# Making the transposed 0/1 incidence with a bf16 DMA transpose instead of four TensorE transposes per graph

## The chip, the cores and the metric

The kernel runs on one core of a Trainium2 chip. A core has TensorE (PE, matrix products into PSUM), VectorE (DVE), ScalarE (ACT), GpSimd (POOL) and SyncE (SP, which here only issues DMAs). The metric is the device time of one execution in microseconds (us). The kernel before took 457.49 us, the median of 3 runs from 456.07 to 458.85.

## The reference

Thirty-two graphs of 256 nodes go through two layers. Only the first layer is a hypergraph convolution, and both layers need the 0/1 pattern of the graph's adjacency. Cut to what matters, for one graph:

```python
H   = (adj != 0)                        # 256 x 256, the incidence
w   = adj[0]                            # hyperedge weights
Dn  = 1 / (H @ w)                       # per node
Be  = 1 / H.sum(axis=0)                 # per hyperedge
conv(x, W, b) = Dn * (H @ (Be * (H.T @ (x @ W.T)))) + b
h   = layer_norm(relu(conv(x, W1, b1)), gamma, beta)
x   = norm(x + conv(h, W2, b2) + x)     # L0 with its residuals
A   = max(H, eye); d = A.sum(-1) ** -0.5
out = norm(x + tanh((d * A * d) @ (x @ W) + b))
```

The transposed incidence is needed because TensorE contracts over partitions: `S = H B^-1 H^T` is made from `H^T`, and so are the row counts.

## The kernel before, in words

Each engine runs its own stream through "slots" (`run_slots`): slots -4 to 5 are written out, the next ones are a loop of four slots, and the last ones are written out again. In slot t an engine works on several graphs at once, each at another stage, and a graph moves through all stages in about seven slots. The order inside a slot is written by hand and every engine keeps it: a wait on a semaphore holds up everything behind it on that engine.

The stages that matter here, for a graph g = t+3 in the others' slot t:

- SP (`load_adj`, `load_x`): loads adjacency, two small vectors (`wd_t`) and x of graph t+4 into one of four buffers, and stores the output of graph t-4.
- DVE L548: `Hb = (adj != 0)` in bf16, semaphore `v_h`; two buffers.
- PE L721: four 128x128 transposes of `Hb` with a bf16 identity into PSUM bank 1 (`psHT`), semaphore `p_ht`. PE's slot number is ahead of the others' by two, so this is written for g = t+1 there. In PE's order it stands between the y product (L705, `hw` times `Shi`) and the transposes of `v` (L729), which wait for ACT's relu (`a_relu0`, L395).
- ACT L400: two copies from PSUM to `HT` in fp32r; each also sums its row (`cnt`). It stands on ACT after the relu L395 and before the copies of `v` transposed (`vhi`, L406 and L410).
- POOL L341 to L345 and L283 to L288: `Be`, its high and low part, `HBlo`; ACT L420: `HBhi`.
- PE L783: the S product, from `HT`, `HBhi` and `HBlo`, at the end of PE's slot.

Products are made as pairs of high and low parts in fp32r, which is why DVE and POOL have many "minus the high part" steps: `vlo` (L518, L526) from `vhi`, `xdlo` (L594) from `xdhi`, `hwlo` (L320, on POOL). The helper `product` records all its matmuls at L637.

Of the kernel before, what the change touches and what calls it, by code (L numbers as in the profile page):

```python
# [38 lines left out]
def bass_resnorm_graph_layers(nc, x, adj, W1, b1, gamma, beta, W2, b2, W, b, out):  # L39
# [34 lines left out]
    def loaded(g, j):  # L74

        return (g - j) * 4 + 16

    ctx = ExitStack()
    with ctx:
# [3 lines left out]
        def sem(name):  # L83
            return ctx.enter_context(nc.semaphore(name))


        ident_bf = sb("ident_bf", [P, P], BF16)
        ident = sb("ident", [P, P])
# [20 lines left out]
        wd_t = sb("wd_t", [P, 4, 2, CT])  # L109
        Hb = sb("Hb", [P, 2, CT, C], BF16)  # L110
        HT = sb("HT", [P, 4, CT, C], F32R)
# [43 lines left out]
        S_BANK, U_BANK, Z_BANK = (2, 3), 1, 6  # L155
        Y_BANK, A_BANK, W_BANK, HT_BANK = 5, 4, 7, 1
        G_BANK, B_BANK = (4, 5), 6
        psHT = ps[:, HT_BANK, 0:C].bitcast(BF16)

# [3 lines left out]
        s_x = [sem(f"x_in{j}") for j in range(4)]  # L163
        s_wd = [sem(f"wd_in{j}") for j in range(4)]
        s_out = [sem(f"out_stored{j}") for j in range(2)]
        s_id0, s_id = sem("ident_zeroed"), sem("consts_made")
# [4 lines left out]

        p_ht, p_s, p_u, p_r0, p_r1 = (
            sem(n) for n in ("ht_in_psum", "s_in_psum", "u_in_psum", "r_in_psum0", "r_in_psum1"))
        p_v0, p_v1, p_w, p_y, p_z = (
# [32 lines left out]
        @block.sync  # L207
        def _(sp):
            def load_adj(g, j):
                sp.dma_start(adj_t[:, j], adj[g].rearrange("(t p) c -> p t c", p=P)).then_inc(s_adj[j], 16)  # L210

            def load_x(g, j):
                sp.dma_start(wd_t[:, j, 0], adj[g, 0].rearrange("(t p) -> p t", p=P),
                             allow_slow_non_contiguous=True).then_inc(s_wd[j], 16)
                sp.dma_start(wd_t[:, j, 1], diag_of(g), allow_slow_non_contiguous=True).then_inc(s_wd[j], 16)
                sp.dma_start(x_t[:, j], x[g].rearrange("(t p) c -> p t c", p=P)).then_inc(s_x[j], 16)

            def diag_of(g):
                flat = adj[g].rearrange("a b -> (a b)")

                return bass.AP(tensor=flat.tensor, offset=flat.offset, ap=[[C + 1, P], [(C + 1) * P, CT]])

            def row(vec, n, copies=1):

                return bass.AP(tensor=vec.tensor, offset=vec.offset, ap=[[0, P]] + [[0, copies]] * (copies > 1) + [[1, n]])

            def load_w1_w2():
                sp.dma_start(W1n, W1.rearrange("(t p) d -> p t d", p=P)).then_inc(s_w1, 16)
                sp.dma_start(W2n, W2.rearrange("(t p) d -> p t d", p=P)).then_inc(s_w2, 16)
                sp.dma_start(gamma_b, row(gamma, DH)).then_inc(s_w2, 16)  # L230
                sp.dma_start(beta_b, row(beta, DH)).then_inc(s_w2, 16)

            def load_rest():
                sp.dma_start(b1_b[:], row(b1, DH)).then_inc(s_wb, 16)
                sp.dma_start(b2_b[:], row(b2, D, CT)).then_inc(s_wb, 16)
                sp.dma_start(bL_b[:], row(b, D)).then_inc(s_wb, 16)
                sp.dma_start(Wn[:], W.rearrange("(t p) d -> p t d", p=P)).then_inc(s_wb, 16)

            def slot(t, k):
                once(t, -2, load_w1_w2)  # L240
                once(t, -1, load_rest)
                if live(t, 4):
                    g, j = t + 4, k
                    if live(g, -4):
                        sp.wait_ge(v_h, g - 3)
                    load_adj(g, j)
                if live(t, 4):
                    g, j = t + 4, k
                    if live(g, -4):
                        sp.wait_ge(v_xb, g - 3)  # L250
                    load_x(g, j)
                if live(t, -4):
                    g, j2 = t - 4, k % 2
                    sp.wait_ge(a_o, g + 1)
                    sp.dma_start(out[g].rearrange("(t p) c -> p t c", p=P), out_t[:, j2]).then_inc(s_out[j2], 16)

            run_slots(sp, slot)
            for j in range(2):
                sp.wait_ge(s_out[j], 16 * NG // 2)

        @block.gpsimd
        def _(pool):
# [13 lines left out]
            pool.wait_ge(s_id, 9)  # L276
            nc.gpsimd.tensor_copy(ident_bf[:], ident[:]).then_inc(s_id, 1)

# [71 lines left out]
        def _(act):  # L350
# [13 lines left out]
            def slot(t, k):  # L364
# [31 lines left out]
                if live(t, 3):  # L396
                    g, j, j2 = t + 3, (k + 3) % 4, (k + 1) % 2
                    act.wait_ge(p_ht, g + 1)
                    for e in range(CT):
                        last = nc.scalar.activation(HT[:, j, e], psHT[:, e * C:(e + 1) * C], ACT.Copy,  # L400
                                                    accum_out=cnt[:, j2, e:e + 1])
                    last.then_inc(a_ht, 1)
# [44 lines left out]
        def _(dve):  # L447
# [17 lines left out]
            def centre_g():  # L465
# [5 lines left out]
                for o in range(DT):  # L471
                    nc.vector.tensor_scalar(Gn[:, o], Gn[:, o], g_mean[:, o:o + 1], None, ALU.subtract).then_inc(g_c, 1)
                dve.wait_ge(s_id, 10)
                for o in range(DT):
# [11 lines left out]
            def slot(t, k):  # L486
# [56 lines left out]
                if live(t, 3):  # L543
                    g, j, j2 = t + 3, (k + 3) % 4, (k + 1) % 2
                    dve.wait_ge(s_adj[j], loaded(g, j))
                    if live(t, 0):
                        dve.wait_ge(v_bnv0, t + 1)
                    nc.vector.tensor_scalar(Hb[:, j2], adj_t[:, j], 0.0, None, ALU.not_equal).then_inc(v_h, 1)  # L548
                if live(t, 0):
# [81 lines left out]
        def _(pe):  # L631
# [13 lines left out]
            def wait_constants():  # L645
                pe.wait_ge(s_id, 10)

# [29 lines left out]
            def slot(t, k):  # L677
# [31 lines left out]
                once(t, -1, wait_constants)  # L709
                if live(t, 1):  # L710
                    g, j2 = t + 1, (k + 1) % 2
                    pe.wait_ge(v_h, g + 1)
                    if live(g, -2):
                        pe.wait_ge(v_z1, g - 1)
                    elif live(g, -2):
                        pe.wait_ge(v_u, g - 1)
                    elif live(g, -1):
                        pe.wait_ge(a_ht, g)
                    for e in range(CT):
                        for c in range(CT):  # L720
                            last = nc.tensor.transpose(psHT[:, e * C + c * P:e * C + (c + 1) * P],  # L721
                                                       Hb[:, j2, c, e * P:(e + 1) * P], ident_bf[:])
                    last.then_inc(p_ht, 1)
                if live(t, -1):
# [24 lines left out]
                if live(t, 0):  # L749
                    g, j, j2 = t, k, k % 2  # L750
                    pe.wait_ge(g_x, g + 1)
                    pe.wait_ge(v_s, g + 1)
                    if live(g, 1):
                        pe.wait_ge(a_ht, g + 2)
                    elif live(g, -1):
                        pe.wait_ge(v_z1, g)
                    elif live(g, -1):
                        pe.wait_ge(v_u, g)
                    for d in range(DT):
# [53 lines left out]
```

## Time and profile before

| | |
|---|---|
| median of 3 runs | 457.49 us |
| span of the profiled execution | 457.3 us |
| PE busy | 425.9 us (93%) |
| DVE busy | 415.6 us (91%) |
| POOL busy | 380.6 us (83%) |
| ACT busy | 327.1 us (72%) |
| DMA queue of SP, share of 16 engines | 21.8% |

The profile is one execution. Busy time is averaged over a ramp of some 40 us, 28 graphs in a steady rhythm, and an end of some 45 us, so what the steady part is bound by has to be read from windows of one graph each. The profile lists each instruction with its start, its duration, and what ended the idle time of its engine before it.

### The profile page before, as it was taken

Reading aid. Unit: us, or ns where it says so; the run is one execution under the profiler, and the core shown is the slowest. Engines: PE = TensorE matmul, PEld = TensorE weight load, DVE = VectorE, ACT = ScalarE, POOL = GpSimd, SP = SyncE. Lnnn points to the kernel's source line nnn. Section 1 sums busy time; section 2 is a strip of 40 time slices with the busy share of each in tenths; the row PEclk is TensorE's granted clock in tenths of the full one; section 3 lists DMA queues with packets and bytes.
Section 4 is the critical chain, followed back from the end, with each engine's and each line's share of the span. In section 5 each row is a group of like instructions: output and inputs, shape, how many; then the busy total and the mean of one; then the engine's idle time right before and its main releaser. Section 6 shows DMA issues by size and latency. Waiting matters only on the chain.

```text
span 457.3 us, 9843 instructions
## 1 busy us (share of the span) xinstructions
PE 425.9 (93%) x3220; PEld 404.8 (89%) x3220; DVE 415.6 (91%) x1072; ACT 327.1 (72%) x709; POOL 380.6 (83%) x719
## 2 busy tenths in 40 slices
PE   2689999999999999999999999999999999999742
PEld 2678999999999999999999999999999999999741
DVE  1878999999999999999999999999999999999741
ACT  3456667777787777777787778777787778776542
POOL 4547789999989899999989899999989999986533
PEclk9899999999999999999999999999999999999965
DMA  7711111222221122222221122222221121000002
GB/s 219 206 44 32 29 40 47 70 70 70 72 69 38 33 69 69 69 69 69 69 51 41 47 69 69 69 69 69 69 48 36 57 70 47 26 23 25 23 24 69
DMA packets 45465, 28.04 MB, mean 61 GB/s; under 512 B 19072, under 2 KB 44800, under 8 KB 45440
## 3 DMA queue, kind: packets, MB, share of 16 engines
q1 hardware_dynamic: 45440, 27.73, 21.8%
q8 instruction: 13, 0.21, 0.2%
q14 instruction: 12, 0.10, 0.1%
HBM read 19.33 MB, written 8.39 MB: 61 GB/s over the span
## 4 chain that ended last, share of the span: by engine, by line
PE 90%; DVE 4%; DMA 2%; SPq 1%; POOL 1%; ACT 1%; issue 1%; ACTq 0%; POOLq 0%
PE ps L637 82%; PE ps L729 3%; PE ps L736 3%; DMA x<-in_L_gnn_beta_dram 2%; PE ps L721 1%; DVE y L497 1%; DVE bn_y L512 0%; DVE vlo L526 0%; DVE xdlo L594 0%; PE ps L662 0%; POOL rs_o L335 0%; DVE th L453 0%; POOL res L328 0%; DVE out_t L453 0%; DVE Hb L548 0%
## 5 line engine op out<-in xcount | busy, mean ns | idle before, releaser
L320 POOL TENSOR_TENSOR hwlo<-hw,hwhi 128x512 fp32r<-128x512 f32 x32 | 45.3, 1417 | 10.9 <-ACT hwhi L374 10.9
L328 POOL TENSOR_TENSOR res<-x,th 128x512 f32<-128x512 f32 x32 | 41.5, 1298 | 8.4 <-ACT th L382 8.4
L440 ACT ACTIVATE x<-y,nb_y,rs_y 128x256 f32<-128x256 f32 x64 | 35.0, 594 | 18.0 <-POOL nb_y L298 17.9
L594 DVE SCALAR_TENSOR_TENSOR xdlo<-x,sc,xdhi 128x256 fp32r<-128x256 f32 x64 | 44.0, 728 | 2.0 <-ACT xdhi L369 2.0
L324 POOL TENSOR_TENSOR xlo<-x_t,xhi 128x512 fp32r<-128x512 f32 x32 | 44.1, 1379 | 0.0
L386 ACT ACTIVATE v<-z 128x512 f32<-128x512 f32 x32 | 20.3, 633 | 31.0 <-DVE z L602 31.0
L637 PE MATMUL ps<-Ghi,vhi 128*128 128x256 f32 x256 | 40.7, 281 | 1.4 <-DVE vlo L526 1.3
L637 PE MATMUL ps<-W1hi,uhi 128*128 128x512 f32 x128 | 40.2, 395 | 0.9 <-DVE ulo L566 0.9
L637 PE MATMUL ps<-Ghi,vlo 128*128 128x256 f32 x256 | 40.8, 282 | 0.0
L637 PE MATMUL ps<-Glo,vhi 128*128 128x256 f32 x256 | 40.8, 282 | 0.0
L637 PE MATMUL ps<-W1lo,uhi 128*128 128x512 f32 x128 | 40.3, 397 | 0.0
L637 PE MATMUL ps<-W1hi,ulo 128*128 128x512 f32 x128 | 40.2, 396 | 0.0
L433 ACT ACTIVATE out_t<-res,nb_o,rs_o 128x256 f32<-128x256 f32 x64 | 35.0, 598 | 4.5 <-POOL nb_o L337 4.3
L637 PEld LDWEIGHTS ps<-Ghi,vhi 128*128 128x128 f32 x256 | 34.7, 189 | 2.0 <-DVE vlo L526 1.2
L400 ACT ACTIVATE HT<-ps 128x256 fp32r<-128x256 bf16 x64 | 23.9, 380 | 17.4 <-PE ps L721 17.4
L288 POOL TENSOR_TENSOR HBlo<-HT,Belo 128x512 fp32r<-128x512 f32 x32 | 33.6, 1051 | 2.5
L637 PEld LDWEIGHTS ps<-Glo,vhi 128*128 128x128 f32 x256 | 34.9, 188 | 0.0
L637 PEld LDWEIGHTS ps<-Ghi,vlo 128*128 128x128 f32 x256 | 34.8, 188 | 0.0
L637 PE MATMUL ps<-HBhi,HT 128*128 128x258 f32 x128 | 26.5, 289 | 6.6 <-POOL HBlo L288 4.0
L426 ACT CAST uhi<-ps 128x512 fp32r<-128x512 f32 x32 | 18.8, 586 | 19.3 <-PE ps L637 19.3
L308 POOL TENSOR_TENSOR sc<-sc_in,half_pow 128x4 f32<-128x4 f32 x32 | 32.4, 1013 | 0.0
L637 PE MATMUL ps<-HT,xdhi 128*128 128x256 f32 x128 | 26.2, 287 | 6.6 <-DVE xdlo L594 6.6
(120 smaller groups left out, 1577.6 us busy)
## 6 DMA issues: line engine op xcount, KB each, us to landing
adj_t<-in_adj_dram SPq DMA_DIRECT2D x32, 256.0 KB, 3.6
x_t<-in_x_dram SPq DMA_DIRECT2D x32, 256.0 KB, 3.0
out_dram<-out_t SPq DMA_DIRECT2D x32, 256.0 KB, 3.0
wd_t<-in_adj_dram SPq DMA_DIRECT2D x64, 1.0 KB, 2.0
z<-in_L_gnn_W_dram SPq DMA_DIRECT2D x2, 512.0 KB, 5.7
b_b<-in_L_gnn_b_dram SPq DMA_DIRECT2D x2, 256.0 KB, 5.3
x<-in_L_gnn_gamma_dram SPq DMA_DIRECT2D x1, 256.0 KB, 5.9
x<-in_L_gnn_beta_dram SPq DMA_DIRECT2D x1, 256.0 KB, 6.9
```

The lines of the kernel that those rows point to most:

```text
L288: nc.gpsimd.tensor_tensor(HBlo[:, j2, :, 0:C], HT[:, j].bitcast(F32), Belo[:, j2].unsqueeze(2).to_broadcast([P, CT, C]), ALU.mult).then_in ...
L308: nc.gpsimd.tensor_tensor(sc[:, j], sc_in[:, j2], half_pow[:], ALU.pow).then_inc(g_sc, 1)
L320: nc.gpsimd.tensor_tensor(hwlo[:, j2], hw[:, j2], hwhi[:, j2].bitcast(F32), ALU.subtract).then_inc(g_w, 1)
L324: nc.gpsimd.tensor_tensor(xlo[:, j2], x_t[:, j], xhi[:, j2].bitcast(F32), ALU.subtract).then_inc(g_x, 1)
L328: nc.gpsimd.tensor_tensor(res[:, j2], x1[:, j], th[:, j2], ALU.add).then_inc(g_res, 1)
L386: nc.scalar.activation(v[:, j2, 1], z[:, j2, 1], ACT.Relu).then_inc(a_relu1, 1)
L400: last = nc.scalar.activation(HT[:, j, e], psHT[:, e * C:(e + 1) * C], ACT.Copy, accum_out=cnt[:, j2, e:e + 1])
L426: nc.scalar.copy(uhi[:, j2].rearrange("p t c -> p (t c)"), ps[:, U_BANK]).then_inc(a_u, 1)
L433: last = nc.scalar.activation(out_t[:, j2, c], res[:, j2, c], ACT.Identity, bias=nb_o[:, j2, c:c + 1], scale=rs_o[:, j2, c:c + 1])
L440: last = nc.scalar.activation(x1[:, j, c], y[:, j2, c], ACT.Identity, bias=nb_y[:, j2, c:c + 1], scale=rs_y[:, j2, c:c + 1])
L594: last = nc.vector.scalar_tensor_tensor(xdlo[:, j2, c], x1[:, j, c], sc[:, j, 2 + c:3 + c], xdhi[:, j2, c].bitcast(F32), ALU.mult, ALU.sub ...
L637: last = nc.tensor.matmul(out_ap, left(q), right(q), start=(n == 0), stop=(n == total - 1))
```

## The change

The four PE transposes, their PSUM tile, the bf16 identity and the semaphore `p_ht` are gone. SP issues one DMA transpose per graph instead (`turn_h`), from `Hb` to a new bf16 buffer `HTb` in SBUF. ACT makes `HT` from `HTb`, and waits for the DMA's semaphore `s_ht` instead of PE. DVE writes `Hb` in another layout (column block first), so that one transpose with 128x512 elements covers the graph, and waits for the transpose of two graphs earlier before it overwrites the buffer. The loads are split into `load_wd` and `load_x`, and in the loop the adjacency load now waits for the `Hb` of this slot.

```diff
+            def turn_h(g, j2):
+                sp.dma_start_transpose(HTb[:, j2].rearrange("p t (u c) -> p (t u) c", c=P),
+                                       Hb[:, j2].rearrange("p t u c -> p (t u c)")).then_inc(s_ht[j2], 16)
...
                     g, j = t + 4, k
-                    if live(g, -4):
+                    if not isinstance(t, int):
+                        sp.wait_ge(v_h, t + 4)
+                    elif live(g, -4):
                         sp.wait_ge(v_h, g - 3)
                     load_adj(g, j)
...
                         sp.wait_ge(v_xb, g - 3)
+                    load_wd(g, j)
+                    if not isinstance(t, int):
+                        sp.wait_ge(a_ht, t + 2)
                     load_x(g, j)
+                if live(t, 3):
+                    g, j2 = t + 3, (k + 1) % 2
+                    if isinstance(t, int):
+                        sp.wait_ge(v_h, g + 1)
+                        if live(g, -2):
+                            sp.wait_ge(a_ht, g - 1)
+                    turn_h(g, j2)
...
-                    act.wait_ge(p_ht, g + 1)
+                    act.wait_ge(s_ht[j2], turned(g, j2))
                     for e in range(CT):
-                        last = nc.scalar.activation(HT[:, j, e], psHT[:, e * C:(e + 1) * C], ACT.Copy,
+                        last = nc.scalar.activation(HT[:, j, e], HTb[:, j2, e], ACT.Copy,
...
-                    nc.vector.tensor_scalar(Hb[:, j2], adj_t[:, j], 0.0, None, ALU.not_equal).then_inc(v_h, 1)
+                    if live(g, -2):
+                        dve.wait_ge(s_ht[j2], turned(g - 2, j2))
+                    nc.vector.tensor_scalar(Hb[:, j2].rearrange("p e t c -> p t e c"),
+                                            adj_t[:, j].rearrange("p t (e c) -> p t e c", c=P), 0.0, None,
+                                            ALU.not_equal).then_inc(v_h, 1)
...
-                    pe.wait_ge(v_h, g + 1)
...
-                    for e in range(CT):
-                        for c in range(CT):
-                            last = nc.tensor.transpose(psHT[:, e * C + c * P:e * C + (c + 1) * P],
-                                                       Hb[:, j2, c, e * P:(e + 1) * P], ident_bf[:])
-                    last.then_inc(p_ht, 1)
```

SP, one slot of the loop, before. `ISA` is a wait of its own, `h_ready` is `v_h`, `xb_ready` is `v_xb`, `out_ready` is `a_o`:

```order
L210 ISA [waits h_ready]
L210 DMA adj_t<-in_adj_dram 128x2x256
L213 DMA wd_t<-in_adj_dram 128x2x1 [waits xb_ready]
L215 DMA wd_t<-in_adj_dram 128x2x1
L216 DMA x_t<-in_x_dram 128x2x256
L254 REGISTER_ALU
L255 ISA [waits out_ready]
L255 DMA out_dram<-out_t 128x2x256
```

SP, the same slot, now. `ht_ready` is `a_ht`:

```order
L214 ISA [waits h_ready]
L214 DMA adj_t<-in_adj_dram 128x2x256
L217 DMA wd_t<-in_adj_dram 128x2x1 [waits xb_ready]
L219 DMA wd_t<-in_adj_dram 128x2x1
L266 REGISTER_ALU
L222 DMA x_t<-in_x_dram 128x2x256 [waits ht_ready]
L247 DMA_TRANSPOSE HTb<-Hb 128x4x128
L277 REGISTER_ALU
L278 ISA [waits out_ready]
L278 DMA out_dram<-out_t 128x2x256
```

The transpose stands fifth in the slot, behind four loads; the first wait of the slot is now for the `Hb` that it turns.

PE, the end of the y product and the start of the transposes of `v` in the loop, before:

```order
L637 MATMUL ps<-hwhi,Slo 128x256 x2
L712 REGISTER_ALU
L721 MATMUL ps<-ident_bf,Hb 128x128 [waits z_biased1,h_ready]
L721 MATMUL ps<-ident_bf,Hb 128x128 x3
L729 MATMUL ps<-ident,v 128x128 [waits relu_done0]
L729 MATMUL ps<-ident,v 128x128 x3
```

And now:

```order
L663 MATMUL ps<-hwhi,Slo 128x256 x2
L741 MATMUL ps<-ident,v 128x128 [waits relu_done0]
L741 MATMUL ps<-ident,v 128x128 x3
L748 MATMUL ps<-ident,v 128x128 x4
L663 MATMUL ps<-Whi,zhi 128x256 [waits z_lo]
```

The transposes of `v` follow the y product directly.

SP, the start of the program, now; before, the rows were the same without the transpose:

```order
L214 DMA adj_t<-in_adj_dram 128x2x256
L217 DMA wd_t<-in_adj_dram 128x2x1
L219 DMA wd_t<-in_adj_dram 128x2x1
L222 DMA x_t<-in_x_dram 128x2x256
L247 DMA_TRANSPOSE HTb<-Hb 128x4x128 [waits h_ready]
L234 DMA z<-in_L_gnn_W_dram 128x4x256
```

The loads of the weights (L234 and on) stand behind the first transpose and its wait.

## Rows read from the trace of the kernel before

**Rows 1.** Windows, one graph each: us, busy (count) PE PEld DVE ACT POOL, clock, DMA.

```profile
193.15:206.07 12.92, 12.92 (x103) 12.37 (x102) 12.90 (x31) 10.16 (x24) 11.80 (x22) 1.00 0.22 61
206.07:218.99 12.92, 12.92 (x103) 12.36 (x102) 12.55 (x38) 10.01 (x24) 12.09 (x22) 1.00 0.24 61
...
sum 361.76, PE 361.76 PEld 346.23 DVE 355.80 ACT 279.86 POOL 331.31; mean PE 12.92 PEld 12.37 DVE 12.71 ACT 9.99 POOL 11.83
```

**Rows 2.** The page: the chain that ended last, by line.

```profile
PE ps L637 82%; PE ps L729 3%; PE ps L736 3%; DMA x<-in_L_gnn_beta_dram 2%; PE ps L721 1%; DVE y L497 1%; DVE bn_y L512 0%; DVE vlo L526 0%; DVE xdlo L594 0%; PE ps L662 0%; POOL rs_o L335 0%; DVE th L453 0%; POOL res L328 0%; DVE out_t L453 0%; DVE Hb L548 0%
```

**Rows 3.** Timeline of PE: start, us, engine, line, operation, tiles, count.

```profile
204.81 0.40 PE L721 MATMUL ps<-ident_bf,Hb 128*128 128x128 bf16 x4
205.04 0.60 PE L729 MATMUL ps<-ident,v 128*128 128x128 f32 x4
```

**Rows 4.** Timeline of ACT; in brackets, idle time before and its releaser.

```profile
204.16 0.63 ACT L395 ACTIVATE v<-z 128x512 f32<-128x512 f32 x1
...
205.25 0.38 ACT L400 ACTIVATE HT<-ps 128x256 fp32r<-128x256 bf16 x1 [0.46 <-PE ps L721]
...
218.18 0.38 ACT L400 ACTIVATE HT<-ps 128x256 fp32r<-128x256 bf16 x1 [0.56 <-PE ps L721]
```

**Rows 5.** Timeline of DVE, the incidence.

```profile
209.57 0.42 DVE L548 TENSOR_SCALAR Hb<-adj_t 128x512 bf16<-128x512 f32 x1
```

**Rows 6.** Timeline of SP's DMA issues in one slot.

```profile
209.67 0.37 SPq L213 DMA_DIRECT2D wd_t<-in_adj_dram  x1
210.14 0.42 SPq L215 DMA_DIRECT2D wd_t<-in_adj_dram  x1
210.66 0.42 SPq L216 DMA_DIRECT2D x_t<-in_x_dram  x1
211.33 0.40 SPq L255 DMA_DIRECT2D out_dram<-out_t  x1
```

**Rows 7.** The page: DMA queue, then issues (count, KB each, us to landing).

```profile
q1 hardware_dynamic: 45440, 27.73, 21.8%
...
x_t<-in_x_dram SPq DMA_DIRECT2D x32, 256.0 KB, 3.0
...
wd_t<-in_adj_dram SPq DMA_DIRECT2D x64, 1.0 KB, 2.0
```

**Rows 8.** Timeline of DVE and POOL in two graphs that follow each other.

```profile
200.25 1.96 DVE L594 SCALAR_TENSOR_TENSOR xdlo<-x,sc,xdhi 128x256 fp32r<-128x256 f32 x2
...
200.63 1.30 POOL L320 TENSOR_TENSOR hwlo<-hw,hwhi 128x512 fp32r<-128x512 f32 x1 [0.24 <-ACT hwhi L374]
...
213.19 0.87 DVE L594 SCALAR_TENSOR_TENSOR xdlo<-x,sc,xdhi 128x256 fp32r<-128x256 f32 x2
...
213.67 1.56 POOL L320 TENSOR_TENSOR hwlo<-hw,hwhi 128x512 fp32r<-128x512 f32 x1
```

**Rows 9.** Groups by line: op, tiles, shapes, count, busy us, mean ns, idle.

```profile
L626 DVE BATCH_NORM_STATS2 bn_v<-v 128x6 f32<-128x512 f32 x32 | 21.1, 659 | 0.0
L414 ACT CAST xhi<-x_t 128x512 fp32r<-128x512 f32 x32 | 20.8, 649 | 0.3 <-DMA x_t<-in_x_dram 0.3
...
L426 ACT CAST uhi<-ps 128x512 fp32r<-128x512 f32 x32 | 18.8, 586 | 19.3 <-PE ps L637 19.3
```

**Rows 10.** Timeline of the ramp, several engines.

```profile
4.77 0.38 ACT L400 ACTIVATE HT<-ps 128x256 fp32r<-128x256 bf16 x1 [2.74 <-PE ps L721]
4.81 0.47 SPq L228 DMA_DIRECT2D z<-in_L_gnn_W_dram  x1
...
11.44 0.69 DVE L607 TENSOR_TENSOR Slo<-ps,Shi 128x512 fp32r<-128x512 f32 x1 [0.19 <-ACT Shi L378]
...
12.18 0.15 DVE L506 SCALAR_TENSOR_TENSOR sc_in<-wd_t,ps 128x2 f32<-128x2 f32 x1
...
13.27 0.69 DVE L453 SCALAR_TENSOR_TENSOR th<-z,x 128x512 f32<-128x512 f32 x1 [0.95 <-DMA x<-in_L_gnn_beta_dram]
...
18.86 0.90 PE L637 MATMUL ps<-W1hi,uhi 128*128 128x512 f32 x2 [0.87 <-DVE ulo L566]
```

More of the change, by code:

```diff
@@ L76, in loaded, with turned @@
         return (g - j) * 4 + 16
+    def turned(g, j2):
+        return (g - j2) * 8 + 16
     ctx = ExitStack()
@@ L84, in sem @@
             return ctx.enter_context(nc.semaphore(name))
-        ident_bf = sb("ident_bf", [P, P], BF16)
         ident = sb("ident", [P, P])
@@ L109, in bass_resnorm_graph_layers @@
         wd_t = sb("wd_t", [P, 4, 2, CT])
-        Hb = sb("Hb", [P, 2, CT, C], BF16)
+        Hb = sb("Hb", [P, 2, CT, CT, P], BF16)
+        HTb = sb("HTb", [P, 2, CT, C], BF16)
         HT = sb("HT", [P, 4, CT, C], F32R)
@@ L155, in bass_resnorm_graph_layers @@
         S_BANK, U_BANK, Z_BANK = (2, 3), 1, 6
-        Y_BANK, A_BANK, W_BANK, HT_BANK = 5, 4, 7, 1
+        Y_BANK, A_BANK, W_BANK = 5, 4, 7
         G_BANK, B_BANK = (4, 5), 6
-        psHT = ps[:, HT_BANK, 0:C].bitcast(BF16)
         s_w1, s_w2, s_wb = sem("w1_in"), sem("w2_gamma_beta_in"), sem("w_and_biases_in")
@@ L164, in bass_resnorm_graph_layers @@
         s_wd = [sem(f"wd_in{j}") for j in range(4)]
+        s_ht = [sem(f"ht_turned{j}") for j in range(2)]
         s_out = [sem(f"out_stored{j}") for j in range(2)]
@@ L170, in bass_resnorm_graph_layers @@
         ww_hi, ww_lo = sem("w_weights_hi"), sem("w_weights_lo")
-        p_ht, p_s, p_u, p_r0, p_r1 = (
-            sem(n) for n in ("ht_in_psum", "s_in_psum", "u_in_psum", "r_in_psum0", "r_in_psum1"))
+        p_s, p_u, p_r0, p_r1 = (
+            sem(n) for n in ("s_in_psum", "u_in_psum", "r_in_psum0", "r_in_psum1"))
         p_v0, p_v1, p_w, p_y, p_z = (
@@ L210, in load_adj, with load_wd @@
                 sp.dma_start(adj_t[:, j], adj[g].rearrange("(t p) c -> p t c", p=P)).then_inc(s_adj[j], 16)
-            def load_x(g, j):
+            def load_wd(g, j):
                 sp.dma_start(wd_t[:, j, 0], adj[g, 0].rearrange("(t p) -> p t", p=P),
@@ L215, in load_x @@
                 sp.dma_start(wd_t[:, j, 1], diag_of(g), allow_slow_non_contiguous=True).then_inc(s_wd[j], 16)
+            def load_x(g, j):
                 sp.dma_start(x_t[:, j], x[g].rearrange("(t p) c -> p t c", p=P)).then_inc(s_x[j], 16)
@@ L276, in _ @@
             pool.wait_ge(s_id, 9)
-            nc.gpsimd.tensor_copy(ident_bf[:], ident[:]).then_inc(s_id, 1)
             def slot(t, k):
@@ L472, in centre_g @@
                     nc.vector.tensor_scalar(Gn[:, o], Gn[:, o], g_mean[:, o:o + 1], None, ALU.subtract).then_inc(g_c, 1)
-                dve.wait_ge(s_id, 10)
+                dve.wait_ge(s_id, 9)
                 for o in range(DT):
@@ L645, in wait_constants @@
             def wait_constants():
-                pe.wait_ge(s_id, 10)
+                pe.wait_ge(s_id, 9)
             def transpose_w1():
@@ L709, in slot @@
                 once(t, -1, wait_constants)
-                if live(t, 1):
-                    g, j2 = t + 1, (k + 1) % 2
-                    pe.wait_ge(v_h, g + 1)
[L713 to L718, printed above, removed]
-                    for e in range(CT):
-                        for c in range(CT):
-                            last = nc.tensor.transpose(psHT[:, e * C + c * P:e * C + (c + 1) * P],
-                                                       Hb[:, j2, c, e * P:(e + 1) * P], ident_bf[:])
-                    last.then_inc(p_ht, 1)
                 if live(t, -1):
@@ L752, in slot @@
                     pe.wait_ge(v_s, g + 1)
-                    if live(g, 1):
-                        pe.wait_ge(a_ht, g + 2)
-                    elif live(g, -1):
+                    if live(g, -1):
                         pe.wait_ge(v_z1, g)
-                    elif live(g, -1):
-                        pe.wait_ge(v_u, g)
                     for d in range(DT):
```

## The prediction

> **What bounds the kernel now.** I read the windows of one graph first, because the page's shares mix ramp, rhythm and end. There are 28 such windows, 12.92 us each, from 51 to 413 us; two and their sum are shown [rows 1]. PE is busy for the whole of each at full granted clock (361.76 of 361.76 us). VectorE is next: 12.90 us busy in one graph and 12.55 in the following, in turns. So PE sets the rhythm, but VectorE has only 0.02 and 0.37 us to spare. The chain that ended last says the same [rows 2]: nearly all of it is PE's matmuls, and the transposes in question are 1% of it. What they cost PE is therefore gained, as far as VectorE and the new path of the incidence keep up.
>
> Why VectorE alternates: in one graph `xdlo` (L594, two instructions) takes 1.96 us, in the next 0.87 [rows 8]. In the long case the POOL step L320 started 0.38 us after the first of the pair, and the pair ended only after it; in the short case POOL started behind both and was itself slower (1.56 against 1.30). One of the two has to stand aside. Without that stall of 1.09 us VectorE needs (12.90 + 12.55 - 1.09) / 2 = 12.18 us a graph.
>
> **PE's gain, the transposes.** The four begin at 204.81 and the next instruction's work at 205.04 [rows 3]: 0.23 us a graph, though one row's duration is 0.40, since matmuls overlap. Over 28 graphs in rhythm: 28 x 0.23 = **6.4 us**. The ends of this term are 0 (if PE then only waits there) and 6.4; I take 6.4, since nothing in the graph's other half holds PE back today.
>
> **VectorE's Hb.** The new layout writes the same 512 elements in four runs of 128. It takes 0.42 us now [rows 5]. If the form were to cost what a plain pass over 512 columns costs, as in L626, it would be 0.66 [rows 9]. Between 0 and +0.24 us; I take 0, since runs stay contiguous on both sides. Even +0.24 leaves 12.42 us, below PE's new 12.69, as long as the stall does not come along. The wait added on VectorE is for a transpose issued two graphs earlier and costs nothing unless that is over 20 us late.
>
> **ACT's HT from SBUF.** PSUM to SBUF is 586 ns and SBUF to SBUF 649 for 512 columns [rows 9], so some +0.06 us for the two. ACT has 2.8 us a graph to spare [rows 1], and it idles 0.46 to 0.56 us right there, waiting for PE [rows 4]. Cost nothing.
>
> **The path of the incidence.** This is the step on which the forecast rests. `Hb` ends at 209.57 + 0.42 = 209.99 [rows 5]; ACT starts the `HT` of that graph at 218.18 [rows 4]. That leaves 8.19 us, filled today by waiting for PE's turn. Now SP, freed by the same `Hb`, issues adjacency, two `wd` loads and x ahead of the transpose. Issues follow each other by 0.47 to 0.67 us [rows 6], the longer step where a register is worked on between; 0.06 for the release, then 0.67 + 0.47 + 0.67 + 0.5, puts the transpose at 2.4 us. The landing may then take 8.19 - 2.4 = **5.8 us** before ACT starts later than today, and 5.55 in a rhythm of 12.69.
>
> No DMA transpose is in this trace. From below: the smallest DMA, a `wd` load, lands in 2.0 us [rows 7]. From above: the built instruction names tiles of 16 partitions by 128 columns, and a transposed tile leaves 16 elements, 32 bytes, side by side at the destination. Each run ends at one destination partition; if each is a packet of its own, 128 KB are 4,096 packets. The queue's mean packet took 21.8% x 16 x 457.3 / 45,440 = 35 ns, so 4,096 x 35 / 16 = 9.0 us, and 11.0 us with the 2.0. By bytes it is half of an x load, which lands in 3.0. The x load is issued some 0.5 us ahead on the same queue, so its end is 2.5 us after the transpose's issue; with half its data time behind it (0.5 us) I take **3.0 us** as value, nearest to the x row, which has the same number of partitions and a like size. The incidence then has 2.5 us to spare, and the new transfer is hidden. Nobody else waits: the store behind it on SP, and the adjacency now loaded a graph ahead instead of nearly two, have 12 us.
>
> The Trainium skill speaks on both sides here. "DMA: Bandwidth & Descriptors", section Specifications, wants at least 512 B for line rate, and 32-byte runs are far below; its section "Latency and other measured facts" gives a DMA transpose 261 GB/s, by which 131,072 bytes are an estimated 0.5 us of transfer. By the second the landing would be near 2.5 to 3 us, by the first nearer the upper end. No run here shows either yet.
>
> **The ramp.** The first transpose takes the weights' place in SP's order at 4.81 us [rows 10]. It lands at some 4.81 + 3.0 to 3.5 = 8.1, so the first `HT` starts 3.3 us later than its 4.77. `Slo`, which hangs on it, moves from 11.44 to 14.7; VectorE finishes the steps up to L506 by 12.33 today and then waits 0.95 us for the beta load [rows 10], which swallows that much. So gamma's products and with them the first R product at 18.86 move by 3.3 - 0.95 = **+2.4 us**. The ends: 0, if the order of VectorE hides more, and 3.6.
>
> **Sum.** 457.3 - 6.4 + 2.4 = 453.3 on the profiled execution, whose span lies 0.2 below the median of the runs: **453.5 us**. The end of the kernel has no transposes of the incidence left and is unchanged.
>
> **Rivals.**
>
> *VectorE holds the rhythm.* In the graph with the stall VectorE has 0.02 us to spare, and the relu that L729 waits for ends at 204.16 + 0.63 = 204.79 [rows 4], just when PE would now get there. If the stall keeps its place, only every second graph gains: 14 x 0.23 = 3.2, and 457.3 - 3.2 + 2.4 = 456.5; if PE's lead is lost wholly, 459.7. For it: two graphs of VectorE are 25.45 us, against 25.38 of PE. Against it: the stall is a race lost by tenths, and with PE earlier VectorE reaches L594 without waiting for PE's S product just ahead of it.
>
> *The transpose lands too late.* Slower from a landing of 5.8 us on. ACT waits in order, so `vhi`, `vlo` and the next `Hb` wait too, and a loop closes: from the start of `HT` (205.25) to the end of the next `Hb` (209.99) 4.74 us, then 2.4 to the issue, then the landing. Each us beyond the point adds 28 us; the upper bound of 11.0 gives 18.1 us a graph, 28 x 5.2 = 146 us more, some 605. For it: the bound by packets. Against: the bound by bytes, and 2.8 us of room.
>
> *The stall in every graph.* If VectorE loses the race each time, it needs 12.18 + 1.09 = 13.27 us a graph, 0.35 above today: 457.3 + 9.8 + 2.4 = 469.5. The Trainium skill ("SBUF — State Buffer", section "Who interferes with whom") has VectorE, with two SBUF inputs, and GpSimd exclude each other for a whole instruction, the first to issue winning; the trace agrees with 1.96 against 0.87 us.
>
> **How the numbers follow.** Forecast 0.50; VectorE holds the rhythm 0.22; lands too late 0.22; stall in every graph 0.06. The forecast's own range is 451.1 (no cost in the ramp) to 454.7 (3.6 there), and some 0.9 us more on either side for the spread of the runs. The whole range starts at 450 and has to reach past the second and fourth case into the third until 2 in 10 are left out: I set 480, which a landing of about 6.5 us would give. About 0.5% is what a measurement of this kernel can tell from no change, so the bounds are 455.2 and 459.8: faster 0.52 (nearly all of the forecast, a little of the second case), same 0.22, slower 0.26.
>
> **What would show it.** In the profile after: windows of 12.69 us with PE full (12.8 to 12.9 with VectorE full and PE idle before L741 would be the second case); the transpose issued some 2.4 us after `Hb` and landing in about 3 us, in the list of DMA issues; ACT not waiting for the DMA before `HT` in the rhythm; the first R product at about 21.3 instead of 18.86. The prediction is wrong if ACT's wait for the transpose appears with a microsecond or more per graph, or if `xdlo` takes 1.96 in each graph.

## The result, and the profile after

The changed kernel takes **454.41 us** (median of 20 runs, 452.45 to 457.14) where the kernel before takes 457.37 in as many runs beside it (455.38 to 459.55). The ratio is 0.9934, 95% interval 0.9916 to 0.9952: about 3.0 us faster, against 453.5 us forecast. The profiled execution has a span of 450.9 us. That is 3.5 us below the median, but not all of it is speed: in every run the span is some 1.8 us shorter than the time, and this execution took 452.71 us. It is read for its pieces, not for its total.

First the windows of one graph in the rhythm, after: us, busy (count) of PE, PEld, DVE, ACT and POOL, granted clock, DMA share and GB/s, and the sum over all 28 graphs.

```profile
191.82:204.52 12.70, 12.70 (x99) 12.21 (x98) 12.33 (x35) 10.21 (x23) 11.79 (x23) 1.00 0.29 72
...
242.59:255.29 12.70, 12.70 (x98) 12.10 (x98) 12.70 (x34) 10.19 (x23) 11.89 (x24) 1.00 0.27 72
...
sum 355.40, PE 355.40 PEld 340.82 DVE 347.28 ACT 282.13 POOL 326.95; mean PE 12.69 PEld 12.17 DVE 12.40 ACT 10.08 POOL 11.68
```

Against [rows 1] a graph takes 12.69 us instead of 12.92, and PE is still busy for the whole of it. VectorE falls from 12.71 to 12.40 on average; in four of the 28 windows (the second row is one) it is as full as PE, in the others it has 0.20 to 0.55 us to spare. In these four the pair of `xdlo` still takes some 2 us (1.98 at 97.28, 2.00 at 148.09); so it does in the first and the last window, where VectorE has less other work.

The page after: engines (busy, share, instructions), the transfers, the queue, the chain that ended last by line, and the issues (count, KB, us to landing).

```profile
PE 414.7 (92%) x3092; PEld 395.4 (88%) x3092; DVE 406.5 (90%) x1072; ACT 329.8 (73%) x709; POOL 375.3 (83%) x718
...
DMA packets 62872, 32.23 MB, mean 71 GB/s; under 512 B 36480, under 2 KB 62208, under 8 KB 62848
...
q1 hardware_dynamic: 62848, 31.93, 28.5%
...
PE ps L663 80%; PE ps L741 3%; PE ps L748 3%; DVE y L519 0%; DVE xdlo L620 0%; DVE bn_y L534 0%; POOL rs_o L357 0%; POOL res L350 0%; ACT x L462 0%; ACT xdhi L391 0%; DVE a_pre L599 0%; DVE hw L607 0%; DVE zlo L512 0%; DVE vlo L548 0%; POOL rs_y L318 0%
...
HTb<-Hb SPq DMA_TRANSPOSE x32, 3.1
```

The chain is PE as before [rows 2]; the 1% of the incidence's transposes is gone, and neither the DMA transpose nor the ACT copy behind it is among its lines. In this profile the chain is followed back to 42 us only, so it says nothing of the ramp. The new transfer lands in 3.1 us in the median, beside 3.0 for an x load, as before [rows 7]. The queue carries 62,848 packets instead of 45,440 [rows 7]: 17,408 more, 544 for each of the 32 transposes.

Two groups of the list by line after (op, tiles, shapes, count, busy us, mean ns, idle before and its releaser), and what was waited for in front of ACT's copy:

```profile
L422 ACT ACTIVATE HT<-HTb 128x256 fp32r<-128x256 bf16 x64 | 25.7, 405 | 8.1 <-DMA HTb<-Hb 8.1
...
L620 DVE SCALAR_TENSOR_TENSOR xdlo<-x,sc,xdhi 128x256 fp32r<-128x256 f32 x64 | 34.4, 577 | 2.0 <-ACT xdhi L391 2.0
```

```profile
ACT HT L422 <- DMA HTb<-Hb: 8.1, 2, 6.5
```

ACT waits for the transpose twice, 8.1 us in all, both times in the ramp. In the 28 graphs of the rhythm it never does.

Where the 3.0 us come from: the rhythm gives 361.76 - 355.40 = 6.4 us, and the medians show 3.0, so that 3.4 us are lost outside it; the experiments put 3.8 to 4.6 on the ramp.

### The profile page after: what moved, and what is told of

It is laid out like the page before. It is cut to its first block, busy times and chain, and to the rows that moved or that the text cites. A ratio compares the mean times of both kernels' runs of the same rounds, so it can differ in the third digit from the quotient of the medians.

```text
span 450.9 us, 9648 instructions
## 1 busy us (share of the span) xinstructions
PE 414.7 (92%) x3092; PEld 395.4 (88%) x3092; DVE 406.5 (90%) x1072; ACT 329.8 (73%) x709; POOL 375.3 (83%) x718
## 2 busy tenths in 40 slices
DMA packets 62872, 32.23 MB, mean 71 GB/s; under 512 B 36480, under 2 KB 62208, under 8 KB 62848
## 3 DMA queue, kind: packets, MB, share of 16 engines
q1 hardware_dynamic: 62848, 31.93, 28.5%
## 4 chain that ended last, share of the span: by engine, by line
PE 86%; DVE 2%; POOL 1%; ACT 1%; issue 0%; ACTq 0%; POOLq 0%
PE ps L663 80%; PE ps L741 3%; PE ps L748 3%; DVE y L519 0%; DVE xdlo L620 0%; DVE bn_y L534 0%; POOL rs_o L357 0%; POOL res L350 0%; ACT x L462 0%; ACT xdhi L391 0%; DVE a_pre L599 0%; DVE hw L607 0%; DVE zlo L512 0%; DVE vlo L548 0%; POOL rs_y L318 0%
## 5 line engine op out<-in xcount | busy, mean ns | idle before, releaser
L342 POOL TENSOR_TENSOR hwlo<-hw,hwhi 128x512 fp32r<-128x512 f32 x32 | 47.7, 1491 | 15.2 <-ACT hwhi L396 15.2
L346 POOL TENSOR_TENSOR xlo<-x_t,xhi 128x512 fp32r<-128x512 f32 x32 | 42.6, 1331 | 0.0
L412 ACT CAST zhi<-ps 128x512 fp32r<-128x512 f32 x32 | 18.8, 587 | 24.7 <-PE ps L663 24.4
L620 DVE SCALAR_TENSOR_TENSOR xdlo<-x,sc,xdhi 128x256 fp32r<-128x256 f32 x64 | 34.4, 577 | 2.0 <-ACT xdhi L391 2.0
L663 PEld LDWEIGHTS ps<-HBhi,HT 128*128 128x128 f32 x128 | 20.3, 194 | 15.9 <-issue 12.4
L442 ACT ACTIVATE HBhi<-HT,Behi 128x256 fp32r<-128x256 f32 x64 | 29.2, 503 | 6.8 <-POOL Behi L367 6.8
```

Source lines behind the costliest of these rows:

```text
L342: nc.gpsimd.tensor_tensor(hwlo[:, j2], hw[:, j2], hwhi[:, j2].bitcast(F32), ALU.subtract).then_inc(g_w, 1)
L346: nc.gpsimd.tensor_tensor(xlo[:, j2], x_t[:, j], xhi[:, j2].bitcast(F32), ALU.subtract).then_inc(g_x, 1)
L412: nc.scalar.copy(zhi[:, j2].rearrange("p t c -> p (t c)"), ps[:, Z_BANK]).then_inc(a_z, 1)
L442: last = nc.scalar.activation(HBhi[:, j2, e, 0:C], HT[:, j, e].bitcast(F32), ACT.Copy, scale=Behi[:, j2, e:e + 1].bitcast(F32))
L620: last = nc.vector.scalar_tensor_tensor(xdlo[:, j2, c], x1[:, j, c], sc[:, j, 2 + c:3 + c], xdhi[:, j2, c].bitcast(F32), ALU.mult, ALU.sub ...
L663: last = nc.tensor.matmul(out_ap, left(q), right(q), start=(n == 0), stop=(n == total - 1))
```

## The experiments

My theory: the gain is PE's matmul time and nothing else; the loss is the start, where the incidence of the first graphs now goes through a DMA; the transfer is hidden in the rhythm with some 2 us to spare. Against it stood that the gain comes from VectorE, whose stall at `xdlo` went away; and that the transfer costs something in each graph.

### PE's work put back, its result unused

The kernel after, with the four PE transposes in their old place. Nothing reads what they write, so they are work left over.

```diff
+                if live(t, 1):
+                    g, j2 = t + 1, (k + 1) % 2
+                    pe.wait_ge(v_h, g + 1)
...
+                    for e in range(CT):
+                        for c in range(CT):
+                            nc.tensor.transpose(psHT[:, e * C + c * P:e * C + (c + 1) * P],
+                                                Hb[:, j2, e, c], ident_bf[:])
```

> The changed kernel, with the four bf16 TensorE transposes of each graph put back at their old place as dead work: nothing reads what they write, HT still comes from the DMA transpose. Theory (the gain is TensorE's 0.23 us a graph, and the freed time is also what ended the VectorE stall at xdlo): the windows of one graph are 12.92 us again, xdlo takes 1.96 us in every second graph again, and with the longer ramp of the changed kernel the time is about 457.4 + 3 = 460 us, ratio 1.005 to 1.008. Rival (the gain comes from TensorE, ScalarE and VectorE no longer waiting for each other over Hb and HT, not from the work): windows stay near 12.69 and the ratio near 0.993.

Measured: 461.9 us, ratio 1.0082 (1.0053 to 1.0112). The chain that ended last in this kernel (start, us, what; two pieces that stand 27 graphs apart):

```profile
52.03 11.82 PE ps L666 x88
...
400.81 11.78 PE ps L666 x88
```

From the same matmul of one graph to that of the next it is (400.81 - 52.03) / 27 = 12.92 us again. So the rhythm is the kernel before's, to a hundredth, with the DMA transpose running beside it; and the time is 3.8 us above the before of these runs by the ratio, 4.6 between the medians. That loss lies outside the rhythm. And the alternation of `xdlo` is back. Timeline of DVE in this kernel (start, us, engine, line, operation):

```profile
201.20 1.92 DVE L623 SCALAR_TENSOR_TENSOR xdlo<-x,sc,xdhi 128x256 fp32r<-128x256 f32 x2
...
214.09 0.88 DVE L623 SCALAR_TENSOR_TENSOR xdlo<-x,sc,xdhi 128x256 fp32r<-128x256 f32 x2
```

1.92 and 0.88 us in two graphs that follow each other, as in [rows 8]. The stall belongs to how late PE is, not to where the incidence comes from.

### The first two graphs back on PE

The kernel after, but graphs 0 and 1 are transposed by PE as before, and the DMA begins with the third.

```diff
+    def on_pe(g):
+        return isinstance(g, int) and g < 2
...
-                if live(t, 3):
+                if live(t, 3) and not on_pe(t + 3):
...
+                    if on_pe(g):
+                        act.wait_ge(p_ht, g + 1)
+                    else:
+                        act.wait_ge(s_ht[j2], turned(g, j2))
...
```

> The changed kernel, but the first two graphs are transposed by TensorE as before the change, and SP issues DMA transposes only from the third graph on, so that the weight loads stand in their old place. Theory (the ramp costs some 3 us because the first HT starts at 8.5 instead of 4.8 us): HT at about 4.8, the first R product back near 18.9, rhythm 12.69, and 457.4 - 6.4 = 451 us, ratio 0.986. Rival (the ramp's delay is made good later, and the runs show less gain than the rhythm for another reason): ratio stays near 0.993.

Measured: 451.31 us, ratio 0.9836 (0.9797 to 0.9875). The rhythm is 12.68, the first `HT` starts at 4.81 and the first R product at 19.46 instead of 21.96. It beats both kernels.

> The changed kernel itself, on the same chip as the two others. The ratio should be 0.993 again. Its first profile had a span of 450.9 us, 3.5 below the median of its runs, with TensorE at full granted clock between 20 and 30 us and near 425 us, where the kernel before had 0.87 and 0.86. If that is chance of the one execution, another profile may show a lower clock there and a span of 452 to 455; if it belongs to the change, it is again 1.00 and near 451.

The unchanged kernel after beside it: 455.26 us, ratio 0.993 (0.9897 to 0.9964), rhythm (397.52 - 55.16) / 27 = 12.68. So two graphs at the start are worth 3.95 us between the medians of these two kernels. The ramp alone, added to the kernel before, was 4.6 between medians and 3.8 by the ratio. With intervals of some 1.3 to 1.8 us to either side the two agree; a closer size of the ramp's cost than some 4 us is not shown.

### Which of the two transposes costs

The first graph alone on PE, the second alone, and the first three. Against the kernel with two graphs on PE the edit is the set in `on_pe`, and the counts of the semaphores that hang on it; for the first graph alone:

```diff
-        return isinstance(g, int) and g < 2
+        return isinstance(g, int) and g in (0,)
```

> As the kernel with two graphs on TensorE, but only the first graph's incidence is transposed by TensorE; the second goes by DMA. In the changed kernel the first HT came at 8.5 us instead of 4.8, the second at 16.7 instead of 11.3. Theory A (it is the first transpose that costs the ramp): nearly all of the 4 us come back, ratio about 0.985. Theory B (the second, queued behind the weights, holds ScalarE's HBhi and with it TensorE's S product ahead of the first R product): most of the cost stays, ratio 0.990 to 0.993.

Measured: 453.47 us, ratio 0.9923 (0.9894 to 0.9952).

> The counterpart: only the second graph is transposed by TensorE, the first by DMA at its place ahead of the weight loads. Theory A (the first transpose costs the ramp): ratio about 0.992. Theory B (the second does): the second HT is free of the queue, though TensorE can make it only after the first graph's S product, at some 14.5 us instead of 16.7, so part of the 4 us comes back, ratio 0.987 to 0.990.

Measured: 452.24 us, ratio 0.9892 (0.9849 to 0.9936).

> The first three graphs on TensorE. The third transpose has time, since in the changed kernel ScalarE did not wait for it. Expected: the same as with two, ratio 0.984; if the third transpose too costs something in the ramp, up to 0.5% lower.

Measured: 450.33 us, ratio 0.984 (0.9799 to 0.9881): the same as with two, so no cost of the third transpose can be told.

With the first graph alone on PE the time is that of the kernel after (0.9923 beside 0.993), and its interval is clear of the one with two graphs (up to 0.9875): the second transpose alone is enough to keep most of the loss. The second graph alone stands between, and its interval touches both sides, so what the first transpose costs by itself is not told by the times. The traces tell how both enter. With the first graph on PE, its `HT` starts at 4.75, but the second graph's still waits for the DMA until 14.74, and that graph's S product stands at 18.61 ahead of the first R product (20.47). With the second on PE, its `HT` starts at 14.76, because the first one's came at 8.24 and everything behind it is late; the first R product is at 20.90. In both the R product follows the S product without a gap. With two or three on PE (19.46 and 18.12) it waits for VectorE's `ulo` instead, as in the kernel before [rows 10]. The timeline of the kernel after shows the chain that my prediction left out:

```profile
4.82 1.29 SPq L247 DMA_TRANSPOSE HTb<-Hb  x1
6.16 0.57 SPq L234 DMA_DIRECT2D z<-in_L_gnn_W_dram  x1
...
8.48 0.42 ACT L422 ACTIVATE HT<-HTb 128x256 fp32r<-128x256 bf16 x1 [6.45 <-DMA HTb<-Hb]
...
10.98 1.62 SPq L247 DMA_TRANSPOSE HTb<-Hb  x1
...
16.70 0.42 ACT L422 ACTIVATE HT<-HTb 128x256 fp32r<-128x256 bf16 x1 [1.61 <-DMA HTb<-Hb]
...
19.32 0.91 ACT L442 ACTIVATE HBhi<-HT,Behi 128x256 fp32r<-128x256 f32 x2 [0.29 <-POOL Behi L367]
...
19.79 1.04 POOL L310 TENSOR_TENSOR HBlo<-HT,Belo 128x512 fp32r<-128x512 f32 x1
...
20.73 0.69 DVE L592 TENSOR_TENSOR ulo<-ps,uhi 128x512 fp32r<-128x512 f32 x1 [0.45 <-ACT uhi L448]
...
20.93 0.48 PE L663 MATMUL ps<-HBhi,HT 128*128 128x258 f32 x2 [3.29 <-ACT HBhi L442]
...
21.96 0.63 PE L663 MATMUL ps<-W1hi,uhi 128*128 128x512 f32 x2
```

The second graph's `Hb` ends at 6.97, but its transpose is issued only at 10.98, behind eight loads (four of the weights, four of the next graph), and lands 5.7 us later, the longest landing in the trace. Its `HT` follows at 16.70, `HBhi` at 19.32 and `HBlo` from 19.79 to 20.83, and PE, which works in order, stands 3.29 us in front of that graph's S product before it gets to the first R product behind it. The profile names `HBhi` as what ended that wait, but `HBlo`, which the product also needs, ended 0.6 us later. `ulo` comes late by the same graph: its `uhi` (20.14) stands behind `HBhi` on ACT. In the kernel before, the same step of VectorE was:

```profile
18.04 0.68 DVE L566 TENSOR_TENSOR ulo<-ps,uhi 128x512 fp32r<-128x512 f32 x1
```

### How far the rhythm depends on PE: twice the transposes

The kernel before, each transpose made twice.

```diff
-                    for e in range(CT):
+                    for e in [*range(CT), *range(CT)]:
```

> The kernel before, with the four TensorE transposes of each graph made twice (same result). Theory (TensorE sets the rhythm and four transposes cost 0.23 us): windows of 12.92 + 0.23 = 13.15 us, span about 457.3 + 6.4 = 463.7, and xdlo without its stall or with it more rarely, since VectorE now has 0.7 us to spare. Rival (VectorE holds the rhythm): windows stay at 12.92.

Measured: 461.74 us in one run, 458.79 before beside it. The rhythm is (403.76 - 49.04) / 27 = 13.14 us, 0.22 more for four more transposes, as PE's 0.23 a graph says. But I had also expected the stall to become rarer, since VectorE would have more time. That was wrong. List by line of this kernel, and the same row of the kernel before:

```profile
L594 DVE SCALAR_TENSOR_TENSOR xdlo<-x,sc,xdhi 128x256 fp32r<-128x256 f32 x64 | 53.8, 882 | 2.0 <-ACT xdhi L369 2.0
```

```profile
L594 DVE SCALAR_TENSOR_TENSOR xdlo<-x,sc,xdhi 128x256 fp32r<-128x256 f32 x64 | 44.0, 728 | 2.0 <-ACT xdhi L369 2.0
```

The mean of one `xdlo` is 882 ns; it is 728 in the kernel before and 577 after. More work on PE makes the stall more frequent, less makes it rarer: between 64 and 390 us the pair is long in 21 of 25 graphs here, in 13 of 25 before and in 4 of 26 after. The rows of the race show a reason. Timeline of PE and DVE in the kernel before, at the place of the first row of [rows 8]:

```profile
199.03 0.86 DVE L581 SCALAR_TENSOR_TENSOR hw<-ps,rs_v,bW_b 128x256 f32<-128x256 f32 x2
...
199.47 0.40 PE L637 MATMUL ps<-HBlo,HT 128*128 128x258 f32 x2
...
199.91 0.42 DVE L588 TENSOR_TENSOR HT<-HT,ident 128x256 fp32r<-128x256 f32 x1
```

And the same place in the kernel after, with POOL:

```profile
197.78 0.86 DVE L607 SCALAR_TENSOR_TENSOR hw<-ps,rs_v,bW_b 128x256 f32<-128x256 f32 x2
...
198.14 0.40 PE L663 MATMUL ps<-HBlo,HT 128*128 128x258 f32 x2
...
198.58 0.42 DVE L614 TENSOR_TENSOR HT<-HT,ident 128x256 fp32r<-128x256 f32 x1
...
198.92 0.87 DVE L620 SCALAR_TENSOR_TENSOR xdlo<-x,sc,xdhi 128x256 fp32r<-128x256 f32 x2
...
199.37 1.58 POOL L342 TENSOR_TENSOR hwlo<-hw,hwhi 128x512 fp32r<-128x512 f32 x1 [0.31 <-ACT hwhi L396]
```

VectorE's step ahead of `xdlo` (L588, now L614) needs PE's S product. Before, that product ends at 199.47 + 0.40 = 199.87, and the step starts at 199.91, 0.02 after the end of `hw` (199.89). After, the product ends at 198.54, and the step starts at 198.58, 0.06 ahead of the end of `hw` (198.64), as instructions on VectorE overlap. So `xdlo` gains 0.08 us against POOL's `hwlo`, which hangs on `hw` by way of ACT. The second of the pair starts 0.40 after the first: at 200.65 before, with POOL at 200.63, lost; at 199.32 after, with POOL at 199.37, won. The same holds away from this place. I counted the graphs between 64 and 390 us in eleven traces, all but that with six transposes ahead (below). POOL always starts 1.59 to 1.64 us after `hw` does; what moves is PE's S product. It ends at most 0.80 us after the start of `hw` in each of the 213 pairs that were short, and at least 0.80 in each of the 67 that were long. Why the S product comes later against `hw` with more work on PE is not shown, and no run shifted that step alone.

### The path made longer: one, three and six transposes ahead

The kernel after, with N more transposes of the same incidence issued on SP right ahead of the real one, into a buffer that nobody reads.

```diff
+                    for n in range(N):
+                        sp.dma_start_transpose(HX[:, n, j2].rearrange("p t (u c) -> p (t u) c", c=P),
+                                               Hb[:, j2].rearrange("p t u c -> p (t u c)")).then_inc(s_hx[j2], 16)
                     turn_h(g, j2)
...
```

SP and VectorE also wait for the extra transposes of two graphs earlier, so that no buffer is overwritten too soon.

> The changed kernel with one more DMA transpose of the same size per graph, into a buffer that nothing reads, issued just ahead of the real one on the same queue. It delays the real one by an issue of 1.2 us and some 0.2 to the next, 1.4 in all. In the changed kernel the real one lands some 2.0 us before ScalarE comes to it. Theory (hidden until it is later than that): windows stay at 12.69 us. Rival (any lengthening of the path shows): windows of 12.69 + 1.4 = 14.1 us.

Measured: 457.1 us in one run, 458.79 before beside it, rhythm (397.87 - 54.99) / 27 = 12.70. One more transpose per graph is hidden in the rhythm; ACT waits for `HTb` in the ramp alone.

> As before, with three more DMA transposes ahead of the real one: a delay of 4.3 us, beyond the 2.0 us to spare and the some 0.6 us that the following VectorE step could wait. Theory (the loop HT, vhi, vlo, next Hb, transpose closes): ScalarE waits for the transpose in each graph, and the rhythm is the delay less 2.0 to 2.6 longer, 14.4 to 15.0 us a graph, a span of about 500 to 515 us. Rival (transfers contend or queue, so that each further one costs more than its issue): over 16 us a graph.

Measured: 477.4 us in one run, span 475.6; from `HT` to `HT` 13.33 us (339.30 - 85.99 over 19 graphs), where 14.4 to 15.0 were expected. The direction is right, the size is not. Timeline of DVE, SP and ACT in this kernel, and its waits between 80 and 360 us (us in all, times, longest):

```profile
205.48 0.42 ACT L431 ACTIVATE HT<-HTb 128x256 fp32r<-128x256 bf16 x1 [1.53 <-DMA HTb<-Hb]
...
209.73 0.41 DVE L582 TENSOR_SCALAR Hb<-adj_t 128x512 bf16<-128x512 f32 x1
...
212.33 3.82 SPq L281 DMA_TRANSPOSE HX<-Hb  x3
...
216.19 1.27 SPq L249 DMA_TRANSPOSE HTb<-Hb  x1
...
218.72 0.42 ACT L431 ACTIVATE HT<-HTb 128x256 fp32r<-128x256 bf16 x1 [1.57 <-DMA HTb<-Hb]
```

```profile
ACT HT L431 <- DMA HTb<-Hb: 32.1, 21, 2.3
DVE vlo L549 <- ACT vhi L437: 18.9, 19, 1.7
PE ps L673 <- DVE vlo L557: 7.5, 18, 1.1
```

The loop of the second rival is there, link by link: ACT waits for the transpose, VectorE for ACT, PE for VectorE. `HT` at 205.48 to the end of the next `Hb` at 210.14: 4.66 us. From there to the next `HT` at 218.72: 8.58. Together 13.24, the step that is seen. The expectation needed 4.3 to 4.9 us more path than the 5.5 of the kernel after (below); there were 3.1: 3.67 of issuing (6.05 from the end of `Hb` instead of 2.38; the three issues take 3.82, 1.27 each), less 0.6, since the real one then landed in 2.5 us instead of 3.1. The transfers do not queue up behind each other; what the three cost is SP's issuing.

> The changed kernel with six more DMA transposes ahead of the real one. With three, the start of HT followed the end of Hb by 8.58 us and the rhythm was 4.66 + 8.58 = 13.24 us. Each transpose took 1.27 us of SP's time to issue, and the real one landed 2.5 us after its own issue. Theory (the loop is closed by the path, whatever its length): 8.58 + 3 x 1.27 = 12.4 us, rhythm 4.66 + 12.4 = 17.1 us, span about 475.6 + 28 x (17.1 - 13.3) = 580 us. Rival (further slack appears, or the queue fills and each transpose costs more): 15 us or over 19 us.

Measured: 598.82 us in one run, span 597.0; from `HT` at 301.31 to 387.44 are 5 graphs of 17.23 us, 17.1 expected. The same three waits, between 100 and 400 us:

```profile
ACT HT L431 <- DMA HTb<-Hb: 68.1, 17, 5.6
...
DVE vlo L549 <- ACT vhi L437: 54.0, 17, 4.9
...
PE ps L673 <- DVE vlo L557: 46.8, 17, 4.3
```

The path from the end of `Hb` to `HT` is 12.54 us here, 3.96 longer than with three; the step is 3.99 longer and the span 121 us. From PE's first transpose of `v` in the third graph to that in the thirtieth it is 461.5 us here (75.86 to 537.33) and 357.9 with three (59.28 to 417.19): 104 of the 121 us, 3.84 in each of 27 graphs. Most of the rest, 17, lies ahead of it, in the ramp. So past the point each microsecond of path costs about one in each graph.

## Why the prediction was right, step by step

**PE's gain: right.** 28 x 0.23 = 6.4 was forecast, 6.4 is the difference of the sums of the windows, and the kernel with PE's work put back loses it again by PE's work alone. That the kernel gains only 3.0 is the ramp. (The sum was made on the span of 457.3, taken as 0.2 below the median; a span is some 1.8 below its own time, so the two should not have been compared. 457.5 - 4.0 gives the same 453.5.)

**VectorE: right, with more luck than the text shows.** I gave 0.22 to VectorE holding the rhythm, and argued against it that VectorE would no longer wait for PE's S product ahead of L594. The rows above show the step starting 0.06 ahead of the end of `hw`, and a race won by 0.05 us. The stall is left in six windows of 28, and in four of them VectorE is full. That PE and VectorE lie so close was read rightly from [rows 1]; that the stall would go was argued, not known.

**Hb's layout: right.** 0.41 us in the row below against 0.42 [rows 5]: four runs of 128 cost nothing. **HT from SBUF: right.** 0.41 against 0.38 for one of the two [rows 4], hidden on ACT.

**The path of the incidence: right, in three of four terms.** Timeline of DVE, SP and ACT of one graph after:

```profile
208.06 0.41 DVE L572 TENSOR_SCALAR Hb<-adj_t 128x512 bf16<-128x512 f32 x1
...
210.43 0.37 SPq L222 DMA_DIRECT2D x_t<-in_x_dram  x1
210.85 1.21 SPq L247 DMA_TRANSPOSE HTb<-Hb  x1
212.33 0.40 SPq L278 DMA_DIRECT2D out_dram<-out_t  x1
...
215.43 0.64 ACT L417 ACTIVATE v<-z 128x512 f32<-128x512 f32 x1
...
215.96 0.41 ACT L422 ACTIVATE HT<-HTb 128x256 fp32r<-128x256 bf16 x1
```

`Hb` ends at 208.47, the transpose is issued at 210.85: 2.38 us, 2.4 forecast. With the median landing of 3.1 (3.0 forecast) it lands at 213.95, and `HT`, which follows the relu at once, starts at 215.96: 2.0 us to spare, 2.5 forecast. The loop of the second rival closes where the path from `Hb` to `HT` passes 12.69 - 4.66 = 8.03 us; the kernel has 2.38 + 3.1 = 5.5, and three transposes ahead have 8.58 and lose. The fourth term is SP's own: I gave the transpose's issue 0.5 us like any other [rows 6], and it takes 1.19. That costs nothing here, as only the store stands behind it.

**The upper bound for the landing was far off.** I counted 4,096 packets of 32 bytes; the trace has 544 for a transpose, and (31.93 - 27.73) MB / 32 = 131 KB with them. By the trace's list of packets they are 512 of 256 bytes and 32 of 4 bytes. The 16,384 packets of 256 bytes, which no load or store of this kernel has, took 317 us in all: 19.3 ns each, 9.9 us of engine time for a transpose, 0.62 us on 16 engines. My bound was 9.0 for that. The busy time of the whole queue rose by more: 28.5% x 16 x 450.9 = 2056 us against 21.8% x 16 x 457.3 = 1595 before, 461 us, 14.4 for each transpose. Most of the difference is in the other packets, which took longer than before (those of 1,024 bytes 56.1 ns instead of 53.5). The Trainium skill ("DMA: Bandwidth & Descriptors", section "Latency and other measured facts") has the 261 GB/s that gave an estimate of 0.5 us; the measured 0.62 are 211 GB/s, near that end and far from the other. The place of the landing between the bounds was chosen rightly, by the x row; the 0.22 for the late landing paid for a packet count that did not hold.

**The ramp: the mis-sized term.** Forecast 2.4 us. Measured: 3.4 (6.4 less the 3.0 of the medians), 3.8 or 4.6 with PE's work put back against before, 3.95 with two graphs on PE against after. The first `HT` comes 3.7 us later than in [rows 10], 3.3 forecast. My working followed the first incidence to gamma's products, let VectorE's wait for beta swallow 0.95, and stopped there. That chain moved much as forecast: VectorE, which came to `ulo` at 18.04 before, is free for it at 20.28 after (20.73 less 0.45 of waiting), 2.2 us later. What I missed is the second transpose, queued among the weights: PE is held by the second graph's S product, and `ulo` by that graph's `HBhi` on ACT. The first R product starts 3.1 us later (21.96 against 18.86, 21.3 forecast). In the second profile of the same kernel it starts at 23.16, since the clock there is 0.50 from 21.30 on and the S product takes 1.86 us instead of 1.03; so the 3.1 is a number of one execution, and how the rest of the loss divides behind the R product can't be read from these profiles. With 3.8 in the place of 2.4 the sum on the medians is 457.4 - 6.4 + 3.8 = 454.8, beside 454.4 measured; the forecast of 453.5 was too low by most of what this term lacked.

## What to carry to other kernels

Work moved from a full engine to a DMA gains what the engine's pitch says (the step from the start of one instruction to that of the next, here 0.23 us for the four), not what its instructions last (0.40), and it is hidden as long as its path (issue order on the queue's engine, issue time, landing) fits the slack of the instruction that reads it; work out from which length a loop closes, for behind that point each microsecond counts once per iteration. The first iterations have no slack: keep the old path for as many as the ramp holds, here two graphs, and the gain about doubles (ratio 0.9836 instead of 0.993). Where an engine's step is a race for a shared resource, its outcome goes by hundredths of a microsecond, and any change nearby may move it, for the better here.

## What I had not expected of the hardware

**Issuing a transpose costs SP about three times an ordinary issue.** 1.19 us in the median, against 0.37 to 0.42 for the others [rows 6]; the 2.87 of the longest falls in the ramp, where a `wd` issue too took 2.79; six in a row took 7.75 us. In the chain of three or six ahead this, not the transfer, sets the pace. The list of one tile after (duration ns min/median/max, first and last start), and its landing:

```profile
L247 SPq DMA_TRANSPOSE HTb<-Hb x32: 1188/1190/2873, 4.8 to 386.1; - x32
...
DMA to landing us min/median/max: 2.4/3.1/5.7
```

With earlier transposes ahead of it on the queue, the real one landed faster (2.5 us in the median) than right behind an x load (3.1). That the x load's bytes have gone by then would explain it; no run was made for that.

**The clock granted in the ramp differs between executions of one program.** Windows of 20 to 30 us: the kernel after in its two profiles (the second is the one of "the kernel after again"), and the kernel before.

```profile
20.00:30.00 10.00, 7.44 (x51) 6.55 (x52) 8.69 (x18) 6.34 (x15) 4.92 (x9) 1.00 0.56 111
```

```profile
20.00:30.00 10.00, 7.87 (x32) 6.62 (x32) 6.00 (x12) 3.98 (x9) 4.10 (x6) 0.66 0.50 97
```

```profile
20.00:30.00 10.00, 8.10 (x50) 6.91 (x49) 7.64 (x18) 6.55 (x15) 2.47 (x6) 0.87 0.03 9
```

1.00, 0.66 and 0.87, a mixture of 1.2 and 2.4 GHz within the window; at 1.00 there are 51 matmul instructions of PE in these 10 us, at 0.66 only 32, though the second begins its S product only 0.4 us later (21.30 against 20.93). The spans of the two profiles of one and the same kernel, 450.9 and 454.9, differ by more than the change brings. A gain of 3 us can't be read from two profiled spans; the rhythm and the medians can. What decides the clock in a ramp stays open: no run here was made for it. In the kernel with six transposes ahead, where PE waits 2.8 us in each graph for `vlo` (46.8 us in 17 waits), the clock stands at 0.89 in the rhythm. In all other kernels it is 1.00 there, also with three transposes ahead, where PE is busy for 272.53 of 280 us:

```profile
150.00:240.00 90.00, 75.66 (x507) 71.82 (x507) 70.06 (x173) 52.33 (x114) 60.77 (x116) 0.89 0.45 99
```
